# Feed-forward in two halves of 1408 columns, transposed by DMA, with the down product three halves behind

**Trace summary.** The page is one execution under the profiler, slowest core; times in us unless marked ns, Lnnn a source line. Parts: engine busy times, 40 slices in busy tenths (PEclk is TensorE's granted clock), DMA queues, the critical chain, the costliest instruction groups (busy, mean ns, idle before and its releaser), DMA issues.

```text
span 1300.0 us, 18634 instructions; the slowest of 8 cores (1280.1 to 1300.0 us)
## 1 busy us (share of the span) xinstructions
PE 1091.3 (84%) x6120; PEld 460.4 (35%) x6120; DVE 1020.4 (78%) x1079; ACT 765.6 (59%) x1000; POOL 134.5 (10%) x161
## 2 busy tenths in 40 slices
PE   1798989887988777875896579999999999999996
PEld 1343323332333222321232124444444444444443
DVE  4597877576778859895777768888888888888875
ACT  3668878686778768874843454444444444444442
POOL 1011111101111111111111000000000000000000
PEclk9999989998999879985798788999999999999999
DMA  9947595766787774658786640000000000000000
GB/s 218 245 106 155 121 163 122 133 149 100 151 150 169 110 146 113 147 105 175 137 267 208 204 170 1 33 33 33 34 33 34 33 33 33 33 34 33 17 17 33
DMA packets 112813, 137.47 MB, mean 106 GB/s; under 512 B 80464, under 2 KB 84560, under 8 KB 111952
## 3 DMA queue, kind: packets, MB, share of 16 engines
q1 hardware_dynamic: 101120, 110.86, 34.8%
q0 software_dynamic: 4912, 13.64, 7.0%
q10 hardware_dynamic: 6688, 11.80, 3.0%
HBM read 94.98 MB, written 25.82 MB: 93 GB/s over the span
## 4 chain that ended last, share of the span: by engine, by line
PE 40%; DVE 18%; ACT 13%; DMA 13%; issue 11%; ACTq 2%; POOL 1%; SPq 1%; DVEq 0%; POOLq 0%
PE ps L717 8%; PE ps L593 7%; PE ps L728 6%; PE ps L747 5%; ACT PT L831 4%; DMA dn<-den 4%; DMA x_a<-x 4%; PE ps L611 3%; PE ps L580 3%; PE ps L644 3%; DMA rscr<-rn 2%; DVE h_u L1275 2%; DVE h_u L1260 2%; PE ps L628 2%; DVE h_u L1284 2%
## 5 line engine op out<-in xcount | busy, mean ns | idle before, releaser
L831 ACT ACTIVATE PT<-ps,nb 128x1024 bf16<-128x1024 f32 (+1 forms) x320 | 301.5, 993 | 36.9 <-PE ps L618 13.6
L611 PE MATMUL ps<-qk 64*128 64x512 bf16 (+3 forms) x640 | 123.1, 377 | 83.9 <-ACT PT L831 42.0
L913 ACT ACTIVATE h_y<-h_u 128x1024 f32<-128x1024 f32 (+1 forms) x48 | 47.3, 986 | 243.9 <-DVE h_u L1275 243.9
L717 PE MATMUL ps<-wgT,xqT 128*128 128x512 bf16 (+1 forms) x768 | 172.1, 368 | 6.3 <-ACT h_u L932 4.9
L728 PE MATMUL ps<-wuT,xqT 128*128 128x512 bf16 (+1 forms) x768 | 169.5, 364 | 0.0
L747 PE MATMUL ps<-wdT,hqT 128*128 128x512 bf16 x704 | 161.2, 381 | 6.2 <-ACT hqT L918 6.2
L593 PE MATMUL ps<-xlT,wqk 128*128 128x512 bf16 x512 | 133.8, 408 | 14.1 <-ACT PT L831 13.4
L1418 POOL TENSOR_SCALAR qs_bmc<-qs_bm 128x64 f32<-128x64 f32 (+1 forms) x68 | 81.0, 1192 | 598.2 <-DVE qs_bm L1053 598.2
L644 PE MATMUL ps<-PT,vat 128*64 128x512 bf16 (+3 forms) x640 | 127.3, 395 | 0.0
L1074 DVE SCALAR_TENSOR_TENSOR qx<-qy,qx 128x1024 f32<-128x1024 f32 (+1 forms) x68 | 80.5, 1184 | 48.2 <-ACT qy L807 48.2
L728 PEld LDWEIGHTS ps<-wuT,xqT 128*128 128x128 bf16 x768 | 75.8, 99 | 79.1 <-issue 3.8
(11 more groups left out here) (95 smaller groups left out, 1518.7 us busy)
## 6 DMA issues: line engine op xcount, KB each, us to landing
qx<-wu SPq DMA_DIRECT2D x22, 512.0 KB, 4.4
qx<-wg SPq DMA_DIRECT2D x22, 512.0 KB, 4.8
x_a<-x SPq DMA_DIRECT2D x16, 512.0 KB, 19.0
qx<-wd SPq DMA_DIRECT2D x16, 512.0 KB, 4.3
out<-x_t SPq DMA_DIRECT2D x16, 512.0 KB, 2.6
sw<-qk SPq DMA_DIRECT2D x56, 128.0 KB, 2.6
rb<-rscr SPq DMA_DIRECT2D x28, 256.0 KB, 4.6
xscr<-x_t ACTq DMA_DIRECT2D x12, 512.0 KB, 3.7
```

The costliest lines, as they stand in the source:

```text
L611: mm = te.matmul(ps[:, 512 * h + o:512 * h + 512], q[sl, 1, kc * 128:(kc + 1) * 128], q[sl, 0, qb * 512 + o:(qb + 1) * 512], start=True, s ...
L717: mm = te.matmul(g_bank[k][:, 0:cn], xqT[t % 2].ap()[:, kc, :], wgT.ap()[:, n0:n1, kc, :], start=(kc == 0), stop=(kc == KC - 1))
L831: c.activation(PT[n % NPT].ap()[:, :, o:512], PS[r % 2].ap().rearrange("p (h f) -> p h f", h=2)[:, :, o:512], AFT.Exp, bias=nb12.ap(), sca ...
```

**Timings so far.**

| | before |
|---|---|
| time, median of 3 runs | 1300.01 us (1294.9 to 1304.06) |
| the profiled execution: its time, its span (slowest core) | 1301.75 us, 1300.0 us |
| spans of the 8 cores | 1280.1 to 1300.0 us |
| TensorE matmul busy | 1091.3 us (84%) |
| VectorE busy | 1020.4 us (78%) |
| ScalarE busy | 765.6 us (59%) |
| mean granted TensorE clock, core 0 | 0.936 |

**Task.**

```python
def fp4_quant_dequant(x):
    xb = x.reshape(shape[:-1] + (shape[-1] // 16, 16))
    scale = jnp.max(jnp.abs(xb), axis=-1, keepdims=True) / 6.0
    scale = jnp.maximum(scale, jnp.float32(1e-12))
    xn = xb / scale
    idx = jnp.searchsorted(_MID, jnp.abs(xn))
    q = _GRID[idx] * jnp.sign(xn) * scale
    return q.reshape(shape)

def fp4_linear(x, w):
    return jnp.einsum('bsk,nk->bsn', fp4_quant_dequant(x), fp4_quant_dequant(w))

gate = fp4_linear(x, w_gate)      # w_gate, w_up: (2816, 1024)
y = fp4_linear(x, w_up)
h = silu(gate) * y
return fp4_linear(h, w_down)      # w_down: (1024, 2816)

x = x + attention(layernorm(x))
x = x + ffn(layernorm(x))
```

**Change tried.** A tile's h is made in two groups ("halves") of 1408 columns, each of three chunks of 512, 512 and 384. The quantised x and h are transposed by DMAs that SyncE issues, not by TensorE and ScalarE; the quantised h lies in the place of its own h_u buffer, which is free for the next gate only when the transpose has landed. VectorE's loop handles the reduction and the scaling of one half and the rounding of the half before it in turns, and the down product comes three halves behind gate and up. Its accumulator alternates between two pairs of PSUM banks. The diff, cut to its core:

```diff
--- before.py
+++ after.py
@@ -98,25 +98,12 @@
 N_MULT = 2 * (NP - 1)
 
 
-CH = [(0, 512), (512, 512), (1024, 512), (1536, 512), (2048, 512),
-      (2560, 256)]
-GR = [(0, 1024), (1024, 1024), (2048, 768)]
-NQ = 3 * NT
+CH = [(0, 512), (512, 512), (1024, 384), (1408, 512), (1920, 512),
+      (2432, 384)]
+GW = 1408
+GB = GW // 128
...
-    h_u = [at(f"h_u{i}", OFF_B + 4096 * i, [128, 1024], F32)
+    h_u = [at(f"h_u{i}", OFF_B + 5632 * i, [128, GW], F32)
            for i in range(NH)]
-    h_y = [at(f"h_y{i}", OFF_B + 12288 + 4096 * i, [128, 1024], F32)
+    h_y = [at(f"h_y{i}", OFF_B + 16896 + 5632 * i, [128, GW], F32)
            for i in range(NH)]
-    xu1 = at("xu", OFF_B + 24576, [128, D], F32)
-    xy1 = at("xy", OFF_B + 28672, [128, D], F32)
+    hqb = [at(f"hqb{i}", OFF_B + 5632 * i, [128, GW], BF16)
+           for i in range(NH)]
+    xu1 = at("xu", OFF_B + 33792, [128, D], F32)
+    xy1 = at("xy", OFF_B + 37888, [128, D], F32)
+    hqT = [at(f"hqT{i}", OFF_B + 41984 + 2816 * i if i < 2 else OFF_E + 512,
+              [128, GB, 128], BF16) for i in range(NH)]
+    xqT = [at(f"xqT{i}", OFF_B + 47616 + 2048 * i, [128, KC, 128], BF16)
+           for i in range(2)]
+    hs_bm = [at(f"sm{i}_bm", OFF_B + 51712 + 704 * i, [128, GW // 16], F32)
+             for i in range(2)]
+    hs_bmc = [at(f"sm{i}_bmc", OFF_B + 52064 + 704 * i, [128, GW // 16], F32)
+              for i in range(2)]
+    xqb1 = at("xqb1", 0, [128, D], BF16)
...
-    psO = PS[2]
-    psT = [PS[3].ap()[:, 0:512].bitcast(BF16),
-           PS[3].ap()[:, 512:1024].bitcast(BF16)]
+    psO = [PS[2], PS[3]]
...
@@ -465,6 +452,32 @@
                 scatter(NP - 1 + qb, a, a + 512)
                 spread(NP - 1 + qb, N_MULT + qb, a, a + 512, 512 * (qb % 2),
                        N_MULT + max(0, qb - 1))
+
+            def x_transpose(t):
+                sp.wait_ge(x_out, t + 1)
+                if t >= 2:
+                    sp.wait_ge(pe_u, 6 * (t - 1))
+                sp.dma_start_transpose(out=xqT[t % 2][:], in_=x_q(t)[:]
+                                       ).then_inc(l_xT[t % 2], 16)
+
+            def h_transpose(q):
+                sp.wait_ge(h_out, q + 1)
+                if q >= NH:
+                    sp.wait_ge(pe_down, q - NH + 1)
+                sp.dma_start_transpose(out=hqT[q % NH][:], in_=hqb[q % NH][:]
+                                       ).then_inc(l_hT[q % NH], 16)
+
+            def store_y(t):
+                sp.wait_ge(dve_y, t + 1)
+                sp.dma_start(out=out_v[:, t, :], in_=x_t[t % 4][:]
+                             ).then_inc(l_out[t % 4], 16)
+
+            def load_xf(t):
+                k = t % 4
+                sp.wait_ge(l_x1[(t - 4) % NXC], 16 * ((t - 4) // NXC + 1))
+                sp.wait_ge(l_out[k], 16 * (t // 4))
+                sp.dma_start(out=x_t[k][:], in_=xscr_v[:, t, :]
+                             ).then_inc(l_xf[k], 16)
 
 
             sp.dma_start(out=idn[:], in_=idn_h).then_inc(l_idn, 16)
@@ -538,21 +551,25 @@
                     for k in range(2):
                         sp.wait_ge(l_wt[k], wt_n(NW - 2 + k))
                 if n == 2:
-                    sp.wait_ge(pe_tr, 1)
-                    sp.wait_ge(x_out, 2)
+                    sp.wait_ge(pe_o, NT)
+                    x_transpose(0)
+                    sp.wait_ge(act_sq, NT)
+                    x_transpose(1)
+                    sp.wait_ge(l_xT[0], 16)
                 sp.dma_start(out=wdT.ap()[:, d0:d1, :, :],
                              in_=wd_v[:, d0:d1, :, :]).then_inc(l_wd[n], 16)
 
-            for t in range(NT):
-                k = t % 4
-                sp.wait_ge(dve_y, t + 1)
-                sp.dma_start(out=out_v[:, t, :], in_=x_t[k][:]
-                             ).then_inc(l_out[k], 16)
-                if t + 4 < NT:
-                    sp.wait_ge(l_x1[t % NXC], 16 * (t // NXC + 1))
-                    sp.wait_ge(l_out[k], 16 * (t // 4 + 1))
-                    sp.dma_start(out=x_t[k][:], in_=xscr_v[:, t + 4, :]
-                                 ).then_inc(l_xf[k], 16)
+            for q in range(NQ + 1):
+                t, i = divmod(q, 2)
+                if i == 0 and 2 <= t + 1 < NT:
+                    x_transpose(t + 1)
+                if i == 0 and t >= 2:
+                    store_y(t - 2)
+                if q >= 1:
+                    h_transpose(q - 1)
+                if i == 0 and 2 <= t and t + 2 < NT:
+                    load_xf(t + 2)
+            store_y(NT - 1)
             for k in range(4):
                 sp.wait_ge(l_out[k], 16 * (NT // 4))
 
...
@@ -682,30 +699,14 @@
                                    start=False, stop=True)
                 mm.then_inc(pe_o, 1)
 
-            def transposes(src, n, m):
-                if m >= 2:
-                    te.wait_ge(act_tr, m - 1)
-                for j in range(n):
-                    mm = te.transpose(psT[m % 2][:, j * 128:(j + 1) * 128],
-                                      src[:, j * 128:(j + 1) * 128], idn[:])
-                mm.then_inc(pe_tr, 1)
-
-            def x_transpose(t):
-                te.wait_ge(x_out, t + 1)
-                transposes(x_q(t), KC, TRN["x", t])
-
-            def h_transpose(q):
-                te.wait_ge(h_out, q + 1)
-                transposes(hqb[q % 2], GR[q % 3][1] // 128, TRN["h", q])
-
             def gate_up(q):
-                t, i = divmod(q, 3)
...
@@ -732,21 +733,20 @@
                     mm.then_inc(pe_u, 1)
 
             def down(q):
-                t, i = divmod(q, 3)
-                g0, gn = GR[i]
-                te.wait_ge(act_tr, TRN["h", q] + 1)
+                t, i = divmod(q, 2)
+                te.wait_ge(l_hT[q % NH], 16 * (q // NH + 1))
                 if q == 0:
                     for n in range(3):
                         te.wait_ge(l_wd[n], 16)
                     te.wait_ge(dve_x1, NT)
-                if i == 0 and t:
-                    te.wait_ge(dve_y, t)
-                for jj in range(gn // 128):
-                    j = g0 // 128 + jj
+                if i == 0 and t >= 2:
+                    te.wait_ge(dve_y, t - 1)
+                for jj in range(GB):
+                    j = GB * i + jj
                     for nh in range(2):
                         mm = te.matmul(
-                            psO[:, nh * 512:(nh + 1) * 512],
-                            hqT[q % 2].ap()[:, jj, :],
+                            psO[t % 2][:, nh * 512:(nh + 1) * 512],
+                            hqT[q % NH].ap()[:, jj, :],
                             wdT.ap()[:, 4 * nh:4 * nh + 4, j, :],
                             start=(j == 0), stop=(j == NJ - 1),
                             skip_group_check=True)
@@ -785,18 +785,12 @@
             for i in range(NT):
                 out_proj(i)
 
-            te.wait_ge(dve_x1, 12)
-            x_transpose(0)
-            for q in range(NQ + 2):
-                t, i = divmod(q, 3)
+            te.wait_ge(dve_x1, 13)
+            for q in range(NQ + 3):
                 if q < NQ:
                     gate_up(q)
-                    if i == 2 and t + 1 < NT:
-                        x_transpose(t + 1)
-                if q >= 2:
-                    down(q - 2)
-                if 1 <= q <= NQ:
-                    h_transpose(q - 1)
+                if q >= 3:
+                    down(q - 3)
 
 
         @block.scalar
...
@@ -908,26 +902,20 @@
                              scale=2.0 ** 22).then_inc(x_abs, 1)
 
             def h_abs_(q):
-                F = GR[q % 3][1]
+                k = q % NH
                 c.wait_ge(h_mul, q + 1)
-                c.activation(h_y[q % NH][:, 0:F], h_u[q % NH][:, 0:F],
-                             AFT.Abs, scale=2.0 ** 22).then_inc(h_abs, 1)
-
-            def untranspose(dst, n, m):
-                c.wait_ge(pe_tr, m + 1)
-                c.copy(dst.ap().rearrange("p c f -> p (c f)")[:, 0:n * 128],
-                       psT[m % 2][:, 0:n * 128]).then_inc(act_tr, 1)
+                c.activation(h_y[k][:], h_u[k][:], AFT.Abs, scale=2.0 ** 22
+                             ).then_inc(h_abs, 1)
 
             def gate_up(q):
-                t, i = divmod(q, 3)
-                g0 = GR[i][0]
+                t, i = divmod(q, 2)
                 hs = q % NH
-                for ci in (2 * i, 2 * i + 1):
+                for ci in range(3 * i, 3 * i + 3):
                     n, k = 6 * t + ci, ci % 2
                     c0, cn = CH[ci]
-                    o = c0 - g0
-                    if ci == 2 * i and q >= NH:
-                        c.wait_ge(h_out, q - NH + 1)
+                    o = c0 - GW * i
+                    if ci == 3 * i and q >= NH:
+                        c.wait_ge(l_hT[hs], 16 * (q // NH))
                     c.wait_ge(pe_g, n + 1)
                     c.activation(h_u[hs][:, o:o + cn], g_bank[k][:, 0:cn],
                                  AFT.Silu, scale=rstd2.ap()[:, t:t + 1]
...
@@ -1019,24 +1003,18 @@
```

(139 more changed lines are left out.)

**Forecast.** The prediction took VectorE, just ahead of TensorE, to bound the feed-forward at about 29.2 us a tile. From 1300 us it took 51 us saved and added 13 us lost, giving 1262 us, range 1246 to 1284.

**Outcome.** The edit saved 4.7% of the run time.

The kernel after took 1247.05 us (median of 4 runs, 1238.67 to 1277.16) beside 1302.03 us before (4 runs). One of the four, the 1277.16 us, had one die at a lower clock and is left out of the ratio: 0.9532, with a 95% interval from 0.9473 to 0.9592.

The account below looks back on a forecast made before the run.

Parts of the forecast that it names:

- Neither engine is full; each group must run through its chain before the next.: Feed-forward tile before: VectorE busy 28.6 and TensorE 30.6 of about 32.5 us, as three groups run their chains in turn.
- the 27.7 us that the forecast calls a wait for the quantised h: Feed-forward stage before the change: TensorE was said to have waited 27.7 us for the quantised h.
- The transposes took 2.3 us a tile, so TensorE keeps 28.3 us.: Feed-forward tile: taking 30 transposes off TensorE removes 2.3 us (from 25.1 + 8.5 us for 434), leaving 28.3 us.
- A pass of 1408 takes 1.64 us; VectorE is busy 27.8 us.: VectorE's h passes: 12 in place of 18, 1.64 us each, 19.7 us in place of 20.4; about 27.8 us busy.
- Some 1 to 1.5 us of gaps come on top, so VectorE is the limit at 29.2 us a tile.: VectorE in a feed-forward tile: gaps between dependent passes add 1 to 1.5 us, about 29.2 us, just ahead of TensorE.
- 15.5 tiles save 51 us.: Feed-forward loop: 15.5 tiles, each 3.3 us shorter, give back about 51 us.
- 3 us are lost at the start, 10 us at the end.: Feed-forward's ends, estimates: 3 us for x's DMA behind the last output projection, 10 us for an uncovered last half.
- The DMA transposes have some 10 us of slack with three halves of distance.: Transposes before the down product: 1024 columns land in 4.4 us, leaving some 10 us of slack three halves behind.
- The way in which it might be not faster (late transposes stall TensorE, 1326 us): SyncE's queued transposes land late, stalling ScalarE's evictions and TensorE 2 us a half, 64 us; slower by over 1%: 0.05.

**Why the gain was forecast but came out larger.**

The main cause of the measured gain: TensorE had 30.2 us of matmuls in a tile of 32.6 us and lost the other 2.4 us to waits, most of them for the quantised h; now it has 28.5 us of matmuls and, from the fourth tile on, no wait. The kernel fell to 0.953 of its time (about 1241 us for 1302), and the stretch from the first gate matmul to the last up matmul from 519.6 to 444.5 us. The gain of 4.1 us a tile is 1.7 us of transposes taken off TensorE and 2.4 us of waits taken away. Both parts were tried by undoing. With the transposes back on TensorE (and one accumulator in place of two) TensorE had no gap, a tile took 30.18 us and the kernel 0.972 of the time before. With VectorE taking one half at a time, 1.6 us of waits came back: a tile took 30.14 us and the kernel 0.976. With the down product two halves behind in place of three the tile took 34.08 us, and the kernel was some 1% slower than before (1.011, 1.0024 to 1.0199).

Point by point:

- **"Neither engine is full; each group must run through its chain before the next."** Right. In the trace before TensorE waited for VectorE's bf16 result at the transposes (1.05 and 1.78 us in two neighbouring tiles), and in the trace after it is busy for 160.00 of 160.00 us. (Of the 27.7 us that the forecast calls a wait for the quantised h, the profile puts 25.6 down to it.)
- **"The transposes took 2.3 us a tile, so TensorE keeps 28.3 us."** The remainder was nearly right (28.51 us measured). The cost of the transposes was too high, since it was a sum of busy times, which overlap in the pipeline; by starts, 11 take 0.62 us and 30 take 1.67 us.
- **"A pass of 1408 takes 1.64 us; VectorE is busy 27.8 us."** Right: 1.61 to 1.63 us, and 154.49 us busy in 160, which is 27.5 us in a tile of 28.51. The Trainium skill agrees, in "VectorE: DVE Perf Modes", section "The TRN2 errata — SBUF-src ops pay a fixed extra latency per instruction": by its formula for an fp32 tensor_tensor, (N + 151) / 0.96 ns, 1408 columns take an estimated 1624 ns, beside the measured 1614 ns of the pass that scales h.
- **"Some 1 to 1.5 us of gaps come on top, so VectorE is the limit at 29.2 us a tile."** This step failed. The forecast gives no row for these gaps, and they were too large. With 6 of 22 blocks left out of the down product, which gives TensorE 2.6 us less to do, the tile went down to 27.94 us and no further, and VectorE was busy 312.46 of 320 us with 0.7 us of waits in all: it needs 27.3 us of passes and 0.7 us between them. So TensorE at 28.51 us is the limit, and not VectorE at 29.2, and a tile saves 4.1 and not 3.3 us. The difference of 0.7 us in 16 tiles is 11 us of the miss.
- **"15.5 tiles save 51 us."** This term was too small: the stretch of the gates fell by 75.1 us. By the starts of TensorE's matmuls, as means of the 8 cores and with each counted at its usual distance from the next (216 ns for 512 columns, 56 for a transpose), 25.6 us of it are the transposes. Waits and matmuls at a lower clock than full speed make 39.8 us: they were 47.1 us before and are 7.4 us after, all of these in the first three tiles. The last 9.5 us are 44 matmuls of the down product: at the last up matmul one tile's down products were still to do before, 44 matmuls, and after it is two tiles', 88, as the distance has grown. The forecast had no term for these, and most are done while VectorE still works on the last halves: only 22 of the 88 lie on the chain that ends last. Of the 24 us by which the term was short, 11 are the tile of 28.51 us in place of 29.2, 9.5 are these matmuls, and the rest is about what the half tile that was not counted and a tile before of 32.65 us in place of 32.5 come to.
- **"3 us are lost at the start, 10 us at the end."** Right in size, 2.7 us and 10.2 us, though both stood there as estimates without a row behind them.
- **"The DMA transposes have some 10 us of slack with three halves of distance."** Right, and it is what the change hangs on. A transpose of 1408 columns landed in 3.6 us, and from the fourth tile on TensorE never waited for one. With the down product one half nearer, which takes 14.26 us of distance away, the wait was 3.78 us: so the slack was 14.26 - 3.78 = 10.5 us.
- **The way in which it might be not faster (late transposes stall TensorE, 1326 us)** did not come. With a distance of two halves a stall of this kind did come, once in each tile, for want of distance and not from SyncE's queue, and the kernel was some 1% slower than before.

By the Trainium skill, in "VectorE: DVE Perf Modes", section "Rules for kernel authors", a 128x128 transpose goes to TensorE where PSUM will do as its destination, and to the DMA otherwise. Here the blocks are wanted in SBUF, where ScalarE had to copy them, and the runs agree with the rule's second half (0.953 with the DMA, 0.972 with TensorE). What decided it in these runs is that TensorE sets the tile and that the DMA's 3.6 us are hidden.

Not settled: how much the wider halves do by themselves, since no run here kept three groups of h together with the interleaving; what the second pair of accumulator banks brings, since TensorE had no gap with one pair either when the transposes were back on it; and why the part ahead of the feed-forward took 9 us longer in the profiled execution after.

**What to carry to other kernels.**

When two engines are close to full, work out the floor of each from its starts, not from busy times, and count a gap only if the engine itself makes it: here 28.51 us for TensorE and 27.94 us for VectorE decided what a tile takes. A transpose by DMA is free only behind enough distance; compute when the result lands and when it is wanted. Here it landed 18.0 us behind the end of the next half's gate and up (in the run with two halves of distance TensorE came to it after 14.26 us and waited 3.78); it is wanted 28.5 us behind that end with three halves of distance, and 14.3 us with two. And count what a longer distance moves out of the loop: it comes back at the end, but only the part that nothing there covers.

**What the runs showed of the hardware that was not expected.**

- A wait of TensorE cost more than its length. With the down product only two halves behind, TensorE waited 3.78 us for the transposed h; behind that the granted clock was 0.58 for 3.3 us and 0.90 for 3.1 us more, and 22 matmuls took 6.59 in place of 4.91 us: 1.68 us on top of the wait, once in each tile.
- VectorE's passes that depend on nothing just ahead of them overlap: in the trace after, the next pass starts 1.52 to 1.54 us behind the start of a pass of 1.61 us, and 1.73 us behind one of 1.62 us where it needs its result. These lines of VectorE's timeline show both (line 1261 to 1264 is a dependent pair, 1269 to 1254 and 1254 to 1239 are not):

```profile
1007.53 1.62 DVE L1261 SCALAR_TENSOR_TENSOR h_u<-h_y,h_u 128x1408 f32<-128x1408 f32 x1
1009.26 1.63 DVE L1264 SCALAR_TENSOR_TENSOR h_y<-h_y,h_u 128x1408 f32<-128x1408 f32 x1
...
1013.63 1.61 DVE L1269 SCALAR_TENSOR_TENSOR hqb<-h_y,sm_bmc 128x1408 bf16<-128x1408 f32 x1
1015.15 1.61 DVE L1254 TENSOR_TENSOR h_u<-h_u,sm_bm 128x1408 f32<-128x1408 f32 x1
1016.69 1.61 DVE L1239 TENSOR_TENSOR h_u<-h_u,h_y 128x1408 f32<-128x1408 f32 x1
```

- 11 transposes of 128x128 among matmuls at full clock take 0.62 us of TensorE (granted clock 1.00), 56 ns each from start to start, where the kernel before lists 218 ns for the duration of one.
